# A four-layer graph network: layer 3 as one stage without bias matmuls, joint norm steps and longer rings in layer 2, and weight preparation moved into layer 0

**Profiler page.** How to read it: one execution, slowest core, us unless ns; L and a number is a source line. 1 busy time by engine, 2 the same in 40 slices (tenths; PEclk the granted TensorE clock), 3 DMA queues, 4 the chain that set the end, 5 groups by cost and what they waited for, 6 DMA issues and landing times. The chain is left out here.

```text
span 4996.6 us, 90737 instructions
## 1 busy us (share of the span) xinstructions
PE 4563.9 (91%) x21673; PEld 3506.0 (70%) x21722; DVE 3986.5 (80%) x13147; ACT 2805.1 (56%) x6326; POOL 2476.3 (50%) x2462
## 2 busy tenths in 40 slices
PE   4999998779999999999888888888799999699998
PEld 3666664448888888888767777777566666577777
DVE  4777778979999999999859999999855555567666
ACT  1787886545555555555547777777611111366565
POOL 3555551237777777777466666666365554000000
PEclk8999996569999999999979999999899999899999
DMA  6777778954444444444468888787555554677775
GB/s 138 210 225 222 223 223 257 298 187 135 150 152 153 149 148 152 153 153 148 143 184 252 244 244 244 243 243 243 183 172 163 163 164 146 193 228 228 223 228 160
DMA packets 911233, 970.10 MB, mean 194 GB/s; under 512 B 104899, under 2 KB 867258, under 8 KB 910892
## 3 DMA queue, kind: packets, MB, share of 16 engines
q1 hardware_dynamic: 500692, 471.58, 32.9%
q10 hardware_dynamic: 327416, 315.35, 18.6%
q0 software_dynamic: 82784, 179.41, 12.3%
HBM read 654.56 MB, written 363.57 MB: 204 GB/s over the span
## 5 line engine op out<-in xcount | busy, mean ns | idle before, releaser
L1186 POOL DMA_INDIRECT nodes_near_rows<-hh_d,source_row x392 | 394.9, 1007 | 401.3 <-DVE nodes_weighted L1403 292.6
L586 POOL DMA_INDIRECT layer_xg<-in_x,edge_rows x392 | 386.7, 987 | 358.5 <-PE layer_t_ps L627 241.5
L884 POOL DMA_INDIRECT nodes_near_rows<-x_d,nodes_cur x392 | 419.0, 1069 | 238.2 <-POOL nodes_cur L879 170.8
L1542 POOL DMA_INDIRECT edges_xg<-x_d,edge_rows x392 | 372.9, 951 | 264.3 <-PE edges_x_ps L1568 172.6
L485 ACT ACTIVATE nodes_x<-nodes_outer_rows,nodes_outer_shift,nodes_outer_rstd 128x256 f32<-128x256 f32 x784 | 428.0, 597 | 61.1 <-issue 51.4
L1597 ACT ACTIVATE edges_xT<-edges_x_ps 128x512 f32<-128x512 f32 x196 | 117.1, 597 | 524.7 <-PE edges_x_ps L1568 524.7
L1806 PE MATMUL nodes_agg<-w_s,nodes_xT 128*128 128x256 f32 x1568 | 405.5, 381 | 0.0
L1004 PE MATMUL nodes_h_ps<-w_h,nodes_x2T 128*128 128x272 f32 x1568 | 392.2, 393 | 8.1 <-ACT nodes_x2T L1081 8.1
L660 PE MATMUL layer_agg<-layer_msg,layer_hot 128*128 128x264 f32 x784 | 314.2, 540 | 73.5 <-issue 65.7
L642 PE MATMUL layer_kv_ps<-w_kv,layer_xT 128*128 128x512 f32 x784 | 372.3, 597 | 1.0 <-DVE layer_made L751 1.0
L994 PE MATMUL nodes_out_ps<-w_b,nodes_hid 128*128 128x256 f32 x1568 | 371.2, 380 | 1.4 <-DVE nodes_inner_rows L925 0.8
(11 more groups left out here) (223 smaller groups left out, 12341.3 us busy)
## 6 DMA issues: line engine op xcount, KB each, us to landing
nodes_xin<-x_d SPq DMA_DIRECT2D x588, 256.0 KB, 3.8
layer_msg<-msg_d SPq DMA_DIRECT2D x392, 132.0 KB
hh_d<-nodes_hh ACTq DMA_DIRECT2D x196, 264.0 KB, 4.1
nodes_msg<-msg_d SPq DMA_DIRECT2D x392, 132.0 KB, 3.1
x_d<-layer_y ACTq DMA_DIRECT2D x196, 256.0 KB, 3.8
x_d<-nodes_x2b ACTq DMA_DIRECT2D x196, 256.0 KB, 3.5
nodes_hin<-hh_d SPq DMA_DIRECT2D x196, 256.0 KB, 3.9
x_d<-nodes_x ACTq DMA_DIRECT2D x196, 256.0 KB
```

What stands on the lines that cost most here:

```text
L586: gp.indirect_dma_start(out=xg[:, c % 8, k, :], out_offset=None, in_=x, in_offset=bass.IndirectOffsetOnAxis(ap=edge_rows[:, c, k:k + 1], a ...
L884: gp.indirect_dma_start(out=near_rows[:, r, h, :], out_offset=None, in_=x1_d, in_offset=bass.IndirectOffsetOnAxis(ap=cur[:, r, h:h + 1], a ...
L1186: gp.indirect_dma_start(out=near_rows[:, u % NR, h, :], out_offset=None, in_=hh_d, in_offset=bass.IndirectOffsetOnAxis(ap=source_row[:, 2 ...
L1542: gp.indirect_dma_start(out=xg[:, c % 8, k, :], out_offset=None, in_=x3_d, in_offset=bass.IndirectOffsetOnAxis(ap=edge_rows[:, c, k:k + 1] ...
```

**Starting point.**

| what | value |
|---|---|
| time, median of 3 | 5001.02 us (4994.6 to 5005.99) |
| time of the profiled execution, its span | 4998.33 us, 4996.6 us |
| TensorE matmul busy | 4563.9 us (91%) |
| VectorE busy | 3986.5 us (80%) |
| ScalarE busy | 2805.1 us (56%) |
| GpSimd busy | 2476.3 us (50%) |
| HBM read, written | 654.56 MB, 363.57 MB |
| granted TensorE clock, mean | 0.938 |

**Computes.**

```python
x = _layernorm(x + _L0_gnn_ref(...))   # attention: exp(clip(k[src] . q[dst])), weighted mean
x = _layernorm(x + _L1_gnn_ref(...))   # sum of neighbours, two 256x256 products, own norm
x = _layernorm(x + _L2_gnn_ref(...))   # graph attention with self loops, own norm inside
x = _layernorm(x + _L3_gnn_ref(...))   # below

def _L3_gnn_ref(x, edge_index, edge_attr, Wq, bq, Wk, bk, Wv, bv, We, Ws, bs):
    q = (x @ Wq + bq).reshape(n, H, C)
    k = (x @ Wk + bk).reshape(n, H, C)
    v = (x @ Wv + bv).reshape(n, H, C)
    e = (edge_attr @ We).reshape(-1, H, C)
    alpha = jnp.sum(q[dst] * (k[src] + e), axis=-1) / jnp.sqrt(jnp.float32(C))
    amax = jax.ops.segment_max(alpha, dst, num_segments=n)
    ex = jnp.exp(alpha - amax[dst])
    alpha = ex / jax.ops.segment_sum(ex, dst, num_segments=n)[dst]
    out = jax.ops.segment_sum((v[src] + e) * alpha[:, :, None], dst, num_segments=n)
    return out.reshape(n, HC) + x @ Ws + bs
```

**Modification.**

- **Layer 3** is one stage, `layer3`. The steps of the units run between the steps of the edge chunks from chunk 178 on (`BEGIN`), so that loads of the first windows, the first group's softmax and the units' root products begin there. The window loads wait for the stores of the chunks that they read. The four banks that sum units are those of q and k/v of the chunks.
- The bias matmul (ones times the bias, split in three bf16 parts) is gone from the k/v product and from the units' sum. VectorE adds a bias row in a 128x512 operation of its own: one for each chunk, one for each unit. k/v has two banks instead of four.
- The one-hots of the units, and the norm's steps between its moments and its application, go from VectorE and ScalarE to GpSimd: add epsilon, power -0.5, multiply, negate, each waiting for the one before.
- **nodes2**: the gathered rows have 20 ring slots instead of 16, the one-hots 20 instead of 18, the x rows 8 instead of 9, and most lags grow by one. The inner norm of one unit and the outer norm of the unit three before share one square root, one reciprocal and one shift, and the reciprocal and shift stand later in VectorE's step.
- **Preparation**: the combination of attention vectors and biases moves from the end of the preparation into layer 0 (step 61 on), of the split biases one is left; the source ends are cast after the first mask. In layer 0 the edge lists of the softmax groups are loaded at units 8 to 15 instead of ahead of unit 0, and their masks made 18 steps later. The layer 0 weights lie in memory only until that stage ends.

```diff
+def run_then(eng, total, depth, body, begin, units, follow_depth, follow, unroll=8):
+
+
+    head = -(-(depth + 8) // unroll) * unroll
+    loops = (begin - head) // unroll
+
+    def fixed(s):
+        def at(lag):
+            return (None, unroll, s - lag) if 0 <= s - lag < total else None
+        return at
+
+    for s in range(head):
+        body(fixed(s))
+    with eng.Fori(0, loops) as times:
+        for j in range(unroll):
+            body(lambda lag: (times, unroll, head + j - lag))
+    for s in range(head + loops * unroll, begin + units + follow_depth):
+        if s < total + depth:
+            body(fixed(s))
+        if s >= begin:
+            follow(s - begin, lambda lag: s - begin - lag if 0 <= s - begin - lag < units else None)
...
-                for h in range(H):
-                    sp.dma_start(pairs[h * 2 * GU:(h + 1) * 2 * GU, 0:WHOLE, :],
-                                 windows[0:WHOLE * 2 * GU, :].rearrange("(g w) x -> w g x", w=2 * GU)).then_inc(pairs_in, 16)
-                    sp.dma_start(pairs[h * REST:(h + 1) * REST, WHOLE, :], windows[WHOLE * 2 * GU:TILES, :]).then_inc(pairs_in, 16)
                 for u in range(UNITS):
+                    if 8 <= u < 8 + H:
+                        h = u - 8
+                        sp.wait_ge(lists_out, 16)
+                        sp.dma_start(pairs[h * 2 * GU:(h + 1) * 2 * GU, 0:WHOLE, :],
+                                     windows[0:WHOLE * 2 * GU, :].rearrange("(g w) x -> w g x", w=2 * GU)).then_inc(pairs_in, 16)
+                        sp.dma_start(pairs[h * REST:(h + 1) * REST, WHOLE, :], windows[WHOLE * 2 * GU:TILES, :]).then_inc(pairs_in, 16)
...
+        MASKS, WEIGHTS = U0 + 24, U0 + 56
...
-        NR, HR, XR, WR, HOT, LATER = 16, 5, 9, 4, 18, 12
+        NR, HR, XR, WR, HOT, LATER = 20, 5, 8, 4, 20, 12
...
+                    if at(20) is not None or at(23) is not None:
+                        b, of = two_norms(s - 1, at(20), at(23))
+                        ve.wait_ge(rooted, s - 19)
+                        nc.vector.reciprocal(rstd[:, b, of, :], dev[:, b, of, :]).then_inc(inverted, 1)
...
+                    if at(20) is not None or at(23) is not None:
+                        b, of = two_norms(s - 1, at(20), at(23))
+                        ve.wait_ge(inverted, s - 19)
+                        nc.vector.scalar_tensor_tensor(shift[:, b, of, :], moments[:, b, of, :, 0], -1.0, rstd[:, b, of, :], ALU.mult, ALU.mult)\
+                            .then_inc(shifted, 1)
...
+                    if at(19) is not None or at(22) is not None:
+                        b, of = two_norms(s, at(19), at(22))
+                        if at(19) is not None:
+                            act.wait_ge(inner_merged, at(19) + 1)
+                        if at(22) is not None:
+                            act.wait_ge(outer_merged, at(22) + 1)
+                        nc.scalar.activation(dev[:, b, of, :], moments[:, b, of, :, 1], ACT.Sqrt, bias=eps_ln[:, :]).then_inc(rooted, 1)
...
-    def edges3(sb, ps, sem, sems, block):
+    def layer3(sb, ps, sem, sems, block):
...
-        kv_ps = [ps(f"kv_ps{k}") for k in range(4)]
+        kv_ps = [ps(f"kv_ps{k}") for k in range(2)]
...
+        BEGIN = EC - 18
...
+                def units(s, at):
+                    u = at(16)
+                    if u is not None:
+                        if u >= 4:
+                            gp.wait_ge(summed, u - 3)
+                        for h in range(2):
+                            last = gp.tensor_scalar(hot[:, u % 4, h, :], iota[:, :], target_rel[:, 2 * u + h:2 * u + h + 1], None, ALU.is_equal)
+                        last.then_inc(hot_ready, 1)
+                    u = at(20)
+                    if u is not None:
+                        b = u % 4
+                        gp.wait_ge(ln["merged"], u + 1)
+                        if u >= 4:
+                            gp.wait_ge(ln["normed"], u - 3)
+                        link(gp.tensor_scalar(ln["spread"][:, b, :], ln["moments"][:, b, :, 1], LN_EPS, None, ALU.add))
+                        link(gp.tensor_tensor(ln["rstd"][:, b, :], ln["spread"][:, b, :], minus_half[:, :], ALU.pow))
+                        link(gp.tensor_tensor(ln["back"][:, b, :], ln["moments"][:, b, :, 0], ln["rstd"][:, b, :], ALU.mult))
+                        gp.tensor_scalar(ln["shift"][:, b, :], ln["back"][:, b, :], -1.0, None, ALU.mult).then_inc(ln["shifted"], 1)
+                run_units(UNITS, 20, units)
...
+                def units(s, at):
+                    u = at(0)
+                    if u is not None:
+                        r = u % MR
+                        if u >= MR:
+                            sp.wait_ge(weighed, u - MR + 1)
+                        chunks = min(2 * u + 2, EC)
+                        for k in range(8):
+                            if chunks > k:
+                                sp.wait_ge(stored[k], 16 * ((chunks - 1 - k) // 8 + 1))
+                        load_windows(sp, (None, 8, u), first, [(msg3_d, msg[:, r, :, :], msg_in[r])])
+                    u = at(12)
+                    if u is not None:
+                        if u >= XR:
+                            sp.wait_ge(root_turned, u - XR + 1)
+                        load_unit(sp, (None, 8, u), xin[:, u % XR, :, :], x3_d, x_in[u % XR])
+                run_then(sp, EC, 0, body, BEGIN, UNITS, 12, units)
...
-                        if had(c, 4):
-                            pe.wait_ge(joined, num(c) - 3)
-                        nc.tensor.matmul(kv_ps[r][:, :], ones3[:, :], bias3[:, 2 * D:4 * D], start=True, stop=False)
+                        if had(c, 2):
+                            pe.wait_ge(joined, num(c) - 1)
                         for j in range(KC):
-                            last = nc.tensor.matmul(kv_ps[r][:, :], xT[:, b, 0, j, :], w3_kv[:, j, :], start=False, stop=j == KC - 1)
+                            last = nc.tensor.matmul(kv_ps[r][:, :], xT[:, b, 0, j, :], w3_kv[:, j, :], start=j == 0, stop=j == KC - 1)
                         last.then_inc(kv_done, 1)
...
+                    u = at(19)
+                    if u is not None:
+                        pe.wait_ge(root_copied, u + 1)
+                        pe.wait_ge(hot_ready, u + 1)
+                        if u < 2:
+                            pe.wait_ge(q_biased, EC - 1 + u)
+                        elif u < 4:
+                            pe.wait_ge(joined, EC - 3 + u)
+                        else:
+                            pe.wait_ge(ln["normed"], u - 3)
+                        pe.wait_ge(weighed, u + 1)
+                        for h in range(2):
+                            to = agg[u % 4][:, h * D:(h + 1) * D]
+                            for k in range(KC):
+                                nc.tensor.matmul(to, rootT[:, u % 2, k, h, :], w3_s[:, k, :], start=k == 0, stop=False)
+                            last = nc.tensor.matmul(to, hot[:, u % 4, h, :], weighted[:, u % WR, h, :], start=False, stop=True)
+                        last.then_inc(summed, 1)
...
+                        of_chunk = kv_ps[ring(c, 2)]
                         ve.wait_ge(kv_done, num(c) + 1)
-                        ve.wait_ge(e_in[r], turn(c, 8) * 16 + 16)
-                        if had(c, 8):
-                            ve.wait_ge(stored[r], turn(c, 8) * 16)
-                        nc.vector.tensor_tensor(kv[:, r, 0:2 * D].rearrange("p (k w) -> p k w", k=2),
-                                                kv_ps[ring(c, 4)][:, :].rearrange("p (k w) -> p k w", k=2),
-                                                e_row[:, r, :].unsqueeze(1).to_broadcast([P, 2, D]), ALU.add).then_inc(joined, 1)
+                        nc.vector.tensor_tensor(of_chunk[:, :], of_chunk[:, :], kv_bias[:, :], ALU.add).then_inc(kv_biased, 1)
...
+                        nc.vector.tensor_tensor(kv[:, r, 0:2 * D].rearrange("p (k w) -> p k w", k=2),
+                                                kv_ps[ring(c, 2)][:, :].rearrange("p (k w) -> p k w", k=2),
+                                                e_row[:, r, :].unsqueeze(1).to_broadcast([P, 2, D]), ALU.add).then_inc(joined, 1)
...
+                        if u == 0:
+                            ve.wait_ge(root_bias_in, 16)
+                        ve.wait_ge(summed, u + 1)
+                        nc.vector.tensor_tensor(in_halves(agg[u % 4]), in_halves(agg[u % 4]), both(root_bias), ALU.add).then_inc(based, 1)
...
-                            nc.tensor.matmul(to, ones3[:, :], bias3[:, D:2 * D], start=False, stop=False)
...
+    for_layer0.close()
     layers_1_and_2()
-    stage(edges3, "edges3")
-    stage(nodes3, "nodes3")
+    stage(layer3, "layer3")
```

More of the change, by code:

```diff
@@ L341, in _ @@
                 link(last)
[L342 to L347, removed]
+                ve.wait_ge(edges_in[1], 48)
+                nc.vector.tensor_copy(ends_f[:, 1, :, :], ends_c[:, 1, :, :]).then_inc(cast, 1)
```

(143 more changed lines are left out.)

469 lines of the change are left out of this document (205 added, 264 removed).

**After the run.** New time over old: 0.9586, so faster.

The changed kernel takes 4794.22 us (median) against 4999.89 us for the kernel before: a ratio of 0.9586, 95% interval 0.9567 to 0.9605, so 4.1% or 206 us faster. The forecast was 4825 us with a range of 4775 to 4890.

What follows compares the result with a forecast made beforehand. TensorE was taken to pace layer 3, VectorE with TensorE close behind to limit layer 2's second stage. Savings 43 + 43 + 27 + 58 + 15 = 186 us take 5001 to 4815; 10 us contention gives 4825, range 4775 to 4890.

Steps and rivals of the forecast that it cites:

- Bias matmuls, counted as 43 + 43 us: Layer 3: removing bias matmuls saves 0.22 us in each of 196 chunks and 196 units, 43 us each; VectorE stays below TensorE.
- The joint of the stages, counted as 27 us: Layer 3: joining the stages fills TensorE's 31 us gap between last edge matmul and first node transposes; 27 us counted.
- Layer 2's second stage, counted as 58 us: nodes2: VectorE's savings of 58 and 59 us, limited by TensorE busy 862 of 980 us; half counted, 58 us.
- 58 us of waits for the square root: nodes2: VectorE waits 44 us in 148 units for the square root before its reciprocal, or 58 us in 196 units.
- one reciprocal and one shift less: nodes2, VectorE: saves about 0.3 us a unit, another 59 us.
- The start, counted as 15 us: Weight preparation leaves the path, edges are counted earlier, lists no longer hold up the first loads: 15 us.
- a payback: Layer 0: some of the 15 us gained at the start is paid back there; no separate size given.
- The way to slower: Layer 3 units: GpSimd's six operations averaging 0.75 us make a unit 4.5 us, the whole about 5040 us; slower 0.04.

**Why the prediction held, and where its terms were off.**

The total was forecast at 4825 us from a sum of 4815 us, and 4794 us were measured. That the whole came so close is partly luck, since misses offset each other: layer 3 gave 166 us where 113 were counted, layer 2's second stage ahead of it 8 to 15 where 58 were counted, and the start 27 where 15 were counted.

**The main cause: layer 3 had TensorE as its limit, and the change took work and waits from TensorE.** Of the 166 us, 83 are the bias matmuls: with them put back (and VectorE's bias adds left out) the kernel took 4877.5 us instead of 4794.2. 41 come from the waits at one small transpose: with it moved back to the start of TensorE's step the kernel took 4835.1 us. 19 are the fill of the units' pipeline (the steps before its first sums), which now runs between the last chunks: with the units started only after the last chunk it took 4813.0 us. The three sum to 143 us; the other 23 were not taken apart. The barrier between the two stages, which fell away with the start of the second, is a part that no run measured.

**Bias matmuls, counted as 43 + 43 us: right (83 us).** The price was the 0.22 us between the start of the bias matmul and that of the next one, not its busy time of 379 ns, which overlaps the next and would have made the edge part's share 74 us. A chunk went from 3.23 to 3.02 us. That VectorE would stay below TensorE with a 128x512 add in each chunk and unit was right too: it is busy 388 of 500 us in the edge part and 489 of 600 in the units' part, where TensorE is busy 499 and 600.

**The joint of the stages, counted as 27 us: right mechanism, 19 us shown.** That is what starting the units only after the last chunk gave back. The other 12 of the gap's 31 us can be the barrier's, which no run measured alone.

**Missed in layer 3: the wait of TensorE for the shares.** The forecast took the units' part for TensorE's own work plus bias, and treated 633 busy of 690 us as full. The groups of the kernel before, between 4280 and 4970 us, have most of the missing 57 us in one row (busy us, mean ns | idle before, releasers):

```profile
L1785 PE MATMUL nodes_share_ps<-ident,nodes_share 128*128 128x128 f32 (+1 forms) x25 | 7.6, 305 | 53.8 <-DVE nodes_weighted L1718 45.0 <-DVE nodes_share L1741 8.8
```

Of these, 8.8 us are the first group's wait at the joint, and 45.0 us came once for each group of 8 units, 24 times: the transpose overwrites the shares that VectorE still reads for the last unit of the group before, and it stood ahead of the transposes and sums of TensorE's step, so TensorE stood still for 1.9 us. The change puts it at the end, behind the step's transposes and sums, and the wait is gone: 600 busy of 600 us. The moved transpose was in the change, and the forecast had no term for it.

**Layer 2's second stage, counted as 58 us: wrong in its size.** With that stage exactly as before the kernel took 4802.2 us, so the joint norm steps and rings brought 8 us. The forecast took from VectorE 58 us of waits for the square root and 59 us for "one reciprocal and one shift less", and halved the sum. The waits fell by 41 us (53.8 to 12.9), and the reciprocal saved its part (60 to 33 us). The step that failed is the shift: the joint one cost 118.9 us where the two cost 80.5. So VectorE's gain was about 30 us in place of 117, and its waits for TensorE's product ahead of `own` grew from 23.4 to 52.9 us. The timeline of the changed kernel shows why (start and length in us):

```profile
3007.27 0.68 DVE L1377 SCALAR_TENSOR_TENSOR nodes_own<-nodes_own_ps,nodes_hin 128x512 f32<-128x512 f32 x1
...
3007.87 0.16 DVE L1382 RECIPROCAL nodes_rstd<-nodes_dev 128x4 f32<-128x4 f32 x1
3007.95 0.73 DVE L1392 BATCH_NORM_STATS2 nodes_inner_parts<-nodes_agg 128x6 f32<-128x256 f32 x2
...
3008.04 1.26 POOL L1240 TENSOR_TENSOR nodes_own<-nodes_own,nodes_xin 128x512 f32<-128x512 f32 x1 [1.79 <-DVE nodes_own L1377]
...
3008.60 0.71 DVE L1397 SCALAR_TENSOR_TENSOR nodes_shift<-nodes_moments,nodes_rstd 128x4 f32<-128x4 f32 x1
...
3009.24 0.74 DVE L1413 BATCH_NORM_STATS2 nodes_outer_parts<-nodes_outer_rows 128x6 f32<-128x256 f32 x2
```

VectorE's product `own` releases GpSimd's add, which reads two tensors from SBUF from 3008.04 to 3009.30. The shift, whose two inputs lie in SBUF, starts at 3008.60 and ends at 3009.31, with the add, not after its own 0.15 us. The inner statistics also run beside the add, with one input that lies in a PSUM bank, and keep their 0.73 us for two. The new place of the shift, 0.65 us behind the end of `own`, falls into the add of 1.26 us. Of the 192 joint shifts recorded between 2467 and 3540 us, 189 end within 0.05 us of the end of a GpSimd add, so that the mean is four times the shift's own time. The kernel before shows the same, but seldom: between 2700 and 3500 us 15 of its 148 inner shifts took 0.51 to 1.70 us, each ending within 0.05 us of an add's end, and the other 133 took at most 0.16 us. (In 13 of the 15 the recorded start of the shift lies up to 0.40 us ahead of the add's, so which came first can't be read there.) With the shift alone moved 0.7 us later, behind the outer statistics, its mean fell from 597 to 152 ns and the kernel took 4762.2 us, 32 us less than the changed kernel. This agrees with the Trainium skill, "SBUF — State Buffer", section "Who interferes with whom": a VectorE instruction with two SBUF inputs contends with a GpSimd instruction that reads SBUF, and the one that comes second waits until the first is through.

Of the 83 us that VectorE was freed of there, 27 came out of the stage; VectorE's waits for TensorE grew from 53 to 92 us, and TensorE waits for ScalarE's copies at its single work bank. So halving the account of that stage because TensorE was close behind was the right thought, applied to savings that for the most part were not there.

**The start, counted as 15 us: counted too small.** The preparation ends 15.6 us earlier, as thought, and layer 0 got 12 us shorter on top, where a payback had been allowed for. In the first 100 us of layer 0 TensorE is busy for 88.6 us instead of 77.5, since the loads of the first units no longer stand behind 16 list loads (the first now at 57.8 us, before at 99.5). This is read from the two traces; no run tested it.

**The way to slower did not come about.** It needed GpSimd's six operations a unit to average 0.75 us; they average 0.43 (2.6 us a unit, in a unit of 3.2 us). The dearest is the power on 128x2 at 719 ns.

**What to carry to other kernels.**

Price a matmul that is to be removed by the distance between the starts of its neighbours, and look in the same stage for the one small instruction before which the limiting engine stands idle: where it stands in the step can be worth half of the matmuls. Before counting on fewer small VectorE instructions, see at what moment of the step each new place meets a GpSimd instruction, and look at the mean of the group afterwards, since a held instruction counts as busy. Lags and ring sizes belong together: with the lags grown by one, but 16 slots for the gathered rows and 18 for the one-hots instead of 20 and 20, this kernel was 469 us slower. Look also at what stands behind a load that waits for a slot: here the loads of edge attributes behind it came late for TensorE.

**What the runs showed of the hardware.**

- A VectorE operation on 128x4 elements, 152 ns alone, took 597 ns on average when it began beside a GpSimd 128x512 add of 1.26 us. The time held counts as busy: VectorE's busy share of that stage is 96% with it and 91% (851 of 940 us) with the shift moved.
- GpSimd's one-hot on 128x128 took 609 ns where VectorE took 279; its power on 128x2 took 719 ns, other operations on 128x2 between 200 and 236 ns.
- With the gathered rows at 16 and the one-hots at 18 slots, the granted clock of TensorE was 0.82 between 2600 and 3900 us, against 0.98 in the changed kernel's nodes2: a part of the slower time there is TensorE at its lower level of 1.2 GHz.
